# A third key block of the mix split by GpSimd in odd groups

### What does this kernel compute?

```python
def _edge_scores(h, a_k):
    e = jnp.einsum('bid,bjd->bij', h * a_k[:, 0], h)
    return jax.nn.leaky_relu(e, negative_slope=0.2)
# x: (8, 1024, 128) f32, adj: (8, 1024, 1024) int32 of 0 and 1; a_0..a_3: (128, 1)
scores = jnp.where(adj == 1, e_0, -9e15)      # e_1, e_2, e_3 where adj is 2, 3, 4
alpha = jax.nn.softmax(scores, axis=-1)
mix = jnp.einsum('bij,bjd->bid', alpha, h)    # h = x
return _layernorm(x + mix, axis=-1)
```

### What was edited?

In odd groups GpSimd also splits key block 1, so that three of the group's blocks are late ones, and the order of the blocks in the mix of an odd group becomes 0, 4, 5, 6, 7, 1, 2, 3. x is split for the seven key blocks from 1 on, where it was for six from 2 on; the buffers late_hi and late_lo grow to three blocks, x_hi and x_lo to seven.

```diff
-    LATE = G // 2
-    MIX_ORDER = (0, 1, 4, 5, 6, 7, 2, 3)
+    LATE = 1
+    LATE_BLOCKS = ((2, 3), (1, 2, 3))
+    MIX_ORDERS = ((0, 1, 4, 5, 6, 7, 2, 3), (0, 4, 5, 6, 7, 1, 2, 3))
...
+        def lates(g, k):
+
+            return 5 * (g // 2) + 2 * (g % 2) + k + 1
...
             def split_late(g, k):
 
-                whole, nth = probsT[:, g % 2, LATE + k], (G - LATE) * g + k + 1
+                whole, nth = probsT[:, g % 2, LATE_BLOCKS[g % 2][k]], lates(g, k)
...
                 g, at = divmod(s - MIX, G)
-                if at < G - LATE and 0 <= g < LAST_G:
+                if 0 <= g < LAST_G and at < len(LATE_BLOCKS[g % 2]):
                     split_late(g, at)
...
-                j = MIX_ORDER[i]
+                j, late = MIX_ORDERS[g % 2][i], LATE_BLOCKS[g % 2]
                 if j == G:
                     pe.wait_ge(probsT_lo_ready, G * (g + 1))
                     pe.wait_ge(x_lo_ready, g // 2 + 1)
-                if LATE <= j < G:
-                    k = j - LATE
-                    pe.wait_ge(late_lo_ready, (G - LATE) * g + k + 1)
+                if j in late:
+                    k = late.index(j)
+                    pe.wait_ge(late_lo_ready, lates(g, k))
```

### What did one profiled run look like?

One profiled execution on the slowest core, in us unless ns is written; L12 is line 12 of the kernel. 1 busy time (PEld: TensorE's weight loads), 2 busy tenths in 40 slices (PEclk: granted clock), 3 DMA queues, 4 the chain that ended last, 5 costly groups with the idle time before them and its releaser, 6 DMA issues.

```text
span 263.0 us, 5000 instructions
## 1 busy us (share of the span) xinstructions
PE 250.6 (95%) x1567; PEld 209.5 (80%) x1567; DVE 230.0 (87%) x605; ACT 213.2 (81%) x388; POOL 202.9 (77%) x249
## 2 busy tenths in 40 slices
PE   7968989999999999999999999999999999999990
PEld 6857777888878887897878788887878788788890
DVE  0989879899989899899989989998999989998473
ACT  4599969887997979888897979889798979787620
POOL 5473855839899796879999796889869896958851
PEclk9999999999999999999999999999999999999997
DMA  6979997996599998999999998999998799930112
GB/s 175 323 145 124 272 169 156 93 243 112 122 174 226 152 203 122 161 221 167 182 165 190 153 178 168 172 218 165 189 165 159 96 165 205 103 72 4 41 42 81
DMA packets 30155, 41.23 MB, mean 157 GB/s; under 512 B 1968, under 2 KB 18352, under 8 KB 30128
## 3 DMA queue, kind: packets, MB, share of 16 engines
q0 software_dynamic: 8160, 15.73, 55.4%
q1 hardware_dynamic: 21824, 25.17, 27.7%
q10 hardware_dynamic: 144, 0.00, 0.0%
HBM read 37.75 MB, written 4.19 MB: 159 GB/s over the span
## 4 chain that ended last, share of the span: by engine, by line
PE 90%; DVE 4%; ACT 1%; issue 1%; DMA 1%; POOL 0%; DVEq 0%; SPq 0%
PE turned L581 20%; PE S L554 18%; PE mix L608 10%; PE S L562 9%; PE mix L616 8%; PE mix L614 8%; PE mix L615 8%; PE aux L658 3%; PE aux L515 2%; PE S L644 1%; DMA x_sb<-in_x_dram 1%; DVE masked L893 1%; PE turned L515 1%; DVE leaky L867 1%; PE S L608 1%
## 5 line engine op out<-in xcount | busy, mean ns | idle before, releaser
L581 PE MATMUL turned<-ident,probs 128*128 128x128 f32 x512 | 76.6, 273 | 2.6 <-DVE probsT_lo L952 1.2
L581 PEld LDWEIGHTS turned<-ident,probs 128*128 128x128 f32 x512 | 61.5, 140 | 19.4 <-issue 8.8
L775 ACT ACTIVATE probs<-masked,negmax 128x1024 f32<-128x1024 f32 x64 | 73.4, 1146 | 0.1
L767 ACT ACTIVATE leaky<-S 128x896 f32<-128x896 f32 (+7 forms) x63 | 40.9, 649 | 22.2 <-PE S L562 14.4
L893 DVE CUSTOM_DVE_ANT_0 masked<-leaky,edges,oldmin 128x896 f32<-128x896 f32 (+6 forms) x56 | 54.5, 973 | 1.3
L952 DVE TENSOR_TENSOR probsT_lo<-turned,probsT_hi 128x512 fp32r<-128x512 f32 x62 | 42.5, 685 | 10.2 <-ACT probsT_hi L786 10.0
L867 DVE SCALAR_TENSOR_TENSOR leaky<-S,leaky 128x896 f32<-128x896 f32 (+7 forms) x63 | 45.7, 725 | 5.6 <-ACT leaky L767 5.5
L786 ACT CAST probsT_hi<-turned 128x512 fp32r<-128x512 f32 x62 | 37.3, 602 | 10.0 <-PE turned L581 9.6
L396 POOL TENSOR_TENSOR late_lo<-probsT,late_hi 128x512 fp32r<-128x512 f32 x30 | 41.7, 1389 | 2.5
L881 DVE CUSTOM_DVE_ANT_0 masked<-S,edges 128x128 f32<-128x128 f32 (+6 forms) x56 | 38.0, 679 | 0.0
L786 ACT COPY probsT<-turned 128x512 f32<-128x512 f32 x64 | 37.3, 583 | 0.2 <-PE turned L581 0.2
(11 more groups left out here) (101 smaller groups left out, 477.1 us busy)
## 6 DMA issues: line engine op xcount, KB each, us to landing
edges<-in_adj_dram POOLq DMA_DIRECT2D x30, 512.0 KB, 7.6
edges<-no_edges SPq DMA_DIRECT2D x28, 512.0 KB, 4.6
out_dram<-normed SPq DMA_DIRECT2D x15, 256.0 KB, 3.7
x_sb<-in_x_dram SPq DMA_DIRECT2D x7, 512.0 KB, 6.6
adj_sb<-in_adj_dram SPq DMA_DIRECT2D x2, 512.0 KB, 6.9
adj_sb<-in_adj_dram SPq DMA_DIRECT2D x1, 1024.0 KB, 9.1
x_sb<-in_x_dram SPq DMA_DIRECT2D x2, 256.0 KB, 3.3
out_dram<-normed SPq DMA_DIRECT2D x2, 128.0 KB, 1.8
```

Of the source, the lines that this page charges most:

```text
L581: mm = nc.tensor.transpose(turned[:, half, k * P:(k + 1) * P], probs[:, t % 2, j * P:(j + 1) * P], ident[:])
L767: nc.scalar.mul(leaky_cols(J, J * P, N), S[:, t % 2, J * P:N], 1.0 / BIG).then_inc(copied, 1)
L775: nc.scalar.activation(probs[:, t % 2], masked[:, t % 2], ACT.Exp, bias=negmax[:, c:c + 1], scale=-1.0, accum_out=rowsum[:, c:c + 1]).then ...
```

### How fast was the old version?

| | |
|---|---|
| median of 3 runs | 266.02 us (264.8 to 266.89) |
| profiled execution, its span | 264.92 us, 263.0 us |
| TensorE matmul busy | 250.6 us (95%) |
| VectorE, ScalarE, GpSimd busy | 230.0, 213.2, 202.9 us (87%, 81%, 77%) |
| chain that ended last | PE 90%, DVE 4% |
| late_hi (L394) x30: mean; the one at 148.95 | 0.86; 0.62 us |
| late_lo (L396) x30: mean; the one at 149.66 | 1.39; 1.28 us |
| x_hi (L410) at 144.99, x_lo (L414) at 147.15, 768 columns each | 0.84, 1.83 us |

### What was predicted before the run?

TensorE was taken as the bound, 95% of the span busy and 90% of the chain. 266.0 - 0.9 (saving) + 3.6 (stalls for u_lo) = 268.7 us, taken as 268.4, in a range of 265.2 to 270.6 us.

### What happened to the run time?

New time over old: 1.0268, so slower.

The changed kernel took 272.68 us (median of 4 runs, 271.9 to 274.25) against 266.45 us in 4 runs of the kernel before: a ratio of 1.0268, with a 95% interval from 1.0239 to 1.0296, or 6.2 us more. The profiled execution took 272.44 us, its span 270.7 us.

What follows compares the result with a forecast made beforehand.

Steps and rivals of the forecast that it cites:

- the main term: GpSimd's third split in odd groups delays the next batch's u_lo, stalling TensorE at batch starts: 3.6 us in all.
- the saving: TensorE sheds 7 x 0.17 = 1.2 us as block 1 turns split in seven odd groups; counted as 0.9 us.
- The step of it that was wrong: With 1.31 us idle before x_lo, u_lo shifts by 1.05 us; 0.6 us or so is free, stall about 0.4 us.
- The split was put at 0.62 + 1.28 = 1.9 us: GpSimd's one more key block in each odd group costs at least 1.9 us, 2.35 us with the wider x.
- The shares of the batches: TensorE's stall at batch starts: about 0.4 us in each of three batches, 1.2 us in each of two.
- The three batches with the long idle time: GpSimd's 1.31 us gap before x_lo leaves u_lo 1.05 us late, stalling TensorE about 0.4 us each.
- the two with the short one (0.57 us): GpSimd's 0.57 us gap before x_lo leaves u_lo 1.8 us late, stalling TensorE 1.2 us each.
- The first new batch: At the first batch GpSimd has a wide gap, so no stall of TensorE was counted there.
- block 4's wait for the low half of the probabilities: Block 4, right behind block 0, needs probsT's low half; may eat some tenths of the 1.2 us, leaving 0.9 us.
- The wider x was counted at 0.45 us: On GpSimd, x wider by a sixth adds about 0.14 us for x_hi and 0.3 us for x_lo.
- no other wait in which to hide a stall: TensorE, with almost no waits in the steady stages, cannot hide the batch-start stalls, 3.6 us in all.

### Why was the prediction wrong?

The forecast was 268.4 us, 0.9% slower, in a range up to 270.6 us. The changed kernel took 272.68 us against 266.45 us, 2.7% slower, above the range. The direction and the mechanism of the main term held; its size was too small, and the saving came out as a loss.

- **The main cause was named, and mis-sized.** In odd groups GpSimd splits a third key block, and so it is late with u_lo, the low part of a_0 x, for which TensorE waits at each new batch. In all seven batch starts of the changed kernel TensorE took up the scores 0.09 to 0.11 us after u_lo ended. The steps ahead of a new batch account for 5.4 us of the growth in the trace; the forecast for this term was 3.6 us. With everything changed but the third split left out, the kernel took 269.0 us and those steps grew by 0.9 us, so the split accounts for 4.5 of the 5.4 us and the wider x for the rest. With everything changed but u_lo made ahead of GpSimd's late split and load, it took 267.4 us, and the first four of these steps did not grow; the last two grew by 1.25 us each, for an x_lo that was late. The kernel before, measured again with these two, took 265.7 to 265.8 us, and 264.6 us with the same move of u_lo.
- **The step of it that was wrong: in a batch where GpSimd had 1.3 us idle before x_lo, u_lo would shift by 1.05 us, against 0.6 us free, a stall of 0.4 us.** Take such a batch in the middle of the run and measure against the scores of the same tile (at 109.44 before and 112.15 after, 2.71 us later). x_hi began 2.26 us late, x_lo 1.13 us late and u_lo 1.57 us late (121.52 + 2.71 = 124.23, and it began at 125.80), so the batch start lost 0.91 us. The split was put at 0.62 + 1.28 = 1.9 us, from the short ones of the trace before. From the start of its late_hi at 112.40 to the next operation at 114.81 it took 2.41 us, since its late_lo ran 1.75 us and not 1.28 us; 0.18 us more came from the late_hi behind x_lo, 0.80 us where it was 0.61 us. Only about 0.7 us were free, so half a microsecond of error doubled the stall. The means of the trace before, 0.86 + 1.39 = 2.25 us for a split, would have given a stall of 0.8 us in each of three batches and 1.5 us in each of two, an estimate of 5.4 us. That this meets the measured total is in part luck, as the single batches show.
- **The shares of the batches were wrong.** The three batches with the long idle time were to lose 0.4 us each and lost 0.91, 0.91 and 1.45 us; the two with the short one (0.57 us) were to lose 1.2 us each and lost 0.87 and 0.89 us. The idle time of one batch of the kernel before wasn't there to be subtracted in the same batch of the changed one. The largest loss fell on the batch that also holds GpSimd's count of odd rows, in which GpSimd has no idle stretch over 0.15 us; that the count makes the difference is not shown by a run of its own.
- **The first new batch was left out for its idle time of 5.4 us before x_lo, and it lost 0.42 us.** The third split did not use that time up: 3.35 us of it were left. But x_lo began 0.45 us late, because a masking before it took 1.31 us beside x_hi where it had taken 0.75 us, and x_lo and the late_lo behind it together ran 0.4 us longer. With the wider x alone, and no third split, the same start lost 0.63 us.
- **The saving of 0.9 us turned into a loss of 1.2 us.** The forecast gave some tenths of 1.2 us to block 4's wait for the low half of the probabilities, from one batch in which these came in time. There VectorE's masking of 896 columns took 1.15 us. In five of the seven odd groups of the changed kernel it took 1.48 to 1.59 us; in four of these the step grew by 0.32 to 0.33 us, in the last by 0.14 us. In the two where it took 1.15 us, the step shrank by 0.18 and 0.02 us; why the second shrank so little is not known. In the kernel before, block 1 stood between block 0 and block 4 and hid this: its own late batches had the 1.58 us too. With the order alone changed the kernel took 267.0 us against 265.7 us.
- **The wider x was counted at 0.45 us of GpSimd's time within the shift, and at nothing beside it.** The two operations grew by 0.09 and 0.26 us. Run alone, the wider x made the kernel 0.6% slower, 267.35 us against 265.73 us: two batch starts lost 0.63 and 0.27 us, and one masking was held up beside x_hi.
- **What held:** that TensorE is the bound and has no other wait in which to hide a stall. Outside the places named, nearly all steps from tile to tile kept their length within 0.02 us, so each wait of TensorE stayed in the time. The saving by the pace of a split block (0.17 us) is real as well: with u_lo made ahead and GpSimd's count of odd rows put off, odd groups were 0.15 to 0.18 us shorter and the kernel took 264.0 us against 265.8 us. Of this, the move of u_lo alone gives 264.6 us against 265.7 us, and the intervals of the two overlap.

### What carries over to other kernels?

When work moves to an engine off the critical path, don't compare its busy share with the bound's. Follow its fixed program from the added piece to the next thing that the bound waits for, subtract only the idle time between the two, and take the spans at their contended length: here some 0.6 us of slack stood against errors of 0.5 us. The idle time of one period of the old kernel is no constant to subtract in the new one either. If an order moves a consumer one block forward, look at its producer in every period, not in one, for a wait that the old order hid. And a late product can often be made ahead of work that nobody waits for soon; here that was worth 1.1 us in the kernel before and about 5 us in the changed one, where the change itself could give 1.2 us.

### What did the runs show of the hardware?

- **VectorE's masking (two inputs in SBUF) and GpSimd's late_hi hold each other up, and either can be the one to pay.** In the kernel before, VectorE:

```profile
101.67 1.15 DVE L893 CUSTOM_DVE_ANT_0 masked<-leaky,edges,oldmin 128x896 f32<-128x896 f32 x1
...
161.97 1.58 DVE L893 CUSTOM_DVE_ANT_0 masked<-leaky,edges,oldmin 128x896 f32<-128x896 f32 x1
```

and GpSimd:

```profile
101.74 1.56 POOL L394 TENSOR_SCALAR late_hi<-probsT 128x512 fp32r<-128x512 f32 x1 [2.06 <-ACT probsT L786]
...
161.99 0.62 POOL L394 TENSOR_SCALAR late_hi<-probsT 128x512 fp32r<-128x512 f32 x1 [2.00 <-ACT probsT L786]
```

  Started 0.07 us behind the masking, late_hi takes 1.56 us and the masking 1.15 us; started 0.02 us behind it, late_hi takes 0.62 us and the masking 1.58 us. The distance of the starts alone doesn't decide it: at 0.04 us late_hi paid in one batch of the kernel before (131.85, 1.59 us) and the masking in one of the changed kernel (198.37, 1.59 us). With u_lo made ahead in the changed kernel, late_hi began 0.8 us or more behind the masking in six of the seven odd groups, and the masking took 1.15 to 1.18 us in all seven. The Trainium skill, page "SBUF — State Buffer", section "Who interferes with whom", says that a VectorE instruction with two SBUF inputs contends with a GpSimd instruction that reads SBUF, and that the order of issue, not the operation, decides who is blocked. The trace agrees with the first: in the two cases above the one that pays is 0.4 and 0.9 us longer. The second it can't confirm, since it has starts and not issues; by the starts, the masking was first in both cases above and paid in one.
- **GpSimd near its limit gives no sign of it in the chain.** It was 0% of the chain in the slow kernel. Its idle time per batch told it: 3.8 us from tile 24 to 32 before, 1.0 us after, in stretches over 0.15 us. In the run with u_lo ahead it was 0.9 us from tile 24 to 32, and none in the two batches from tile 40 on, behind a count of some 2 us; with the count put off, each of these had 0.9 us again.
- **A span of GpSimd is not the time until its next operation.** u_lo at 125.80 has a span of 1.72 us, and the next operation starts at 127.05, 1.25 us later. The Trainium skill, page "Perfetto Trace Analysis", section "GPSIMD Engine Instruction", advises to go by the spacing of starts; the 2.41 us of the late split above do so. For the one who waits on it the recorded end was the better guide here: TensorE took up the scores 0.09 us after the end of this span, 0.56 us after the next operation had started. Made ahead of the adding load, u_lo had a span of 1.28 to 1.29 us.
